# One of the Winograd products of two row pairs made jointly, by seven products of half width

### What is the reference?

```python
x = x + einsum('bct,bcd->bdt', x, weights[conditions])      # 128 x 128 per row
H = einsum('btd,od->bto', x, W)                             # W is 1024 x 1024
xa = einsum('btd,brd->btr', x, A[adapter_idx])              # rank 16
delta = einsum('btr,bor->bto', xa, Bm[adapter_idx]) * scalings[adapter_idx]
x = x + H + delta
```

### What does the change do?

P2 of an even and the following odd pair is made in one go: the two pairs are the two block rows of a left matrix, B21 is cut into 2 x 2 quarters of 256 columns, and seven Winograd products of 256 columns with 2 contraction blocks (`small_product`, six matmuls each) stand in the even pair's stretch. Three of them accumulate in c_ps for the even pair; four go one after the other through half of bank d_ps, and VectorE adds d_ps into m1 or into p2_b after the first three of them (`add_p2`). ScalarE copies two halves to p2_b (`keep_p5`, `keep_p4`); the odd pair takes m1 as its own product plus p2_b (`sum_m1`, on VectorE, in place of ScalarE's copy). GpSimd makes four more left sums per loop (`y_sums`), and each left operand is split as before. Four right-hand sums are made and split once, at the end of the second pair. The odd pair has no P2; `final_z21` stands between P6 and P7 there. The left operands of the products share fewer buffers (`HOME`), the order of ScalarE and VectorE changes, the second input buffer leaves the arena, and the second pair's outputs are ordered anew.

```diff
...
+    PLACE = (0, 1, 2, None, 3, 4, 5)
+    MADE = (1, 2, 0, None, 4, 5, 3)
+
+    HOME = (0, 1, 2, 3, 0, 1, 6)
...
+            def small_product(bank, half, part, cols, right, opens):
+
+                y_hi, y_lo = y_parts(part)
+                for k in range(2):
+                    t = slice(cols * QUARTER + k * C, cols * QUARTER + (k + 1) * C)
+                    for lhs, v in ((y_hi, 0), (y_hi, 1), (y_lo, 0)):
+                        mm = nc.tensor.matmul(bank[:, half * QUARTER:(half + 1) * QUARTER], lhs[:, t], right[:, v, k, :],
+                                              start=opens and k == 0 and v == 0 and lhs is y_hi,
+                                              stop=k == 1 and lhs is y_lo, skip_group_check=True)
+                mm.then_inc(small_done, 1)
...
+            def even_pair(p, i):
+
+                pe.wait_ge(z_lo_ready, 4 * p - 4)
+                product(0, p, 1, lambda: final_z12(p))
+
+                pe.wait_ge(xa_lo_ready, 2 * p)
+                pe.wait_ge(a_loaded, 32 * (p + 2))
+                pe.wait_ge(x_loaded[1], 16 * i)
+                xa_product(0, 1, 0)
+                pe.wait_ge(x_loaded[0], 16 * (i + 1))
+                xa_product(1, 0, 2)
 
                 pe.wait_ge(z_sum_ready, 3 * p)
-                product(1, final_z12 if second else final_z21)
+                product(1, p, 1, lambda: final_z21(p))
+
+                pe.wait_ge(y_lo_ready, 6 * i - 5 + A12_)
+                small_product(d_ps, 0, A12_, 0, w_parts[3][:, :, 0:2, 0:QUARTER], True)
+                pe.wait_ge(y_lo_ready, 6 * i - 5 + S1_)
+                pe.wait_ge(small_lo_ready, 1)
+                small_product(c_ps, 1, S1_, 0, t1_parts, True)
 
                 pe.wait_ge(m1_ready, p + 1)
-                product(2, final_z21 if second else None)
-
-                product(3)
+                product(2, p, 1)
+
+                pe.wait_ge(p2_copied, 2 * i - 1)
+                small_product(c_ps, 0, A12_, 1, w_parts[3][:, :, 2:4, 0:QUARTER], False)
+                pe.wait_ge(y_lo_ready, 6 * i - 5 + S2_)
+                pe.wait_ge(small_lo_ready, 3)
+                pe.wait_ge(p2_added, 3 * i - 2)
+                small_product(d_ps, 0, S2_, 0, t_parts[:, 1, :, :, :], False)
+
+                pe.wait_ge(xa_lo_ready, 2 * p + 2)
+                pe.wait_ge(u2_ready, p + 1)
+                pe.wait_ge(b_sel_loaded[1], 64 * (p + 1))
+                low_rank(a_ps[0], 1, 0)
+                product(4, p, 1)
+
+                pe.wait_ge(y_lo_ready, 6 * i - 5 + S4_)
+                small_product(c_ps, 1, S4_, 0, w_parts[3][:, :, 2:4, QUARTER:2 * QUARTER], False)
+                pe.wait_ge(b_sel_loaded[0], 64 * (p + 1))
+                low_rank(c_ps, 0, 0).then_inc(lr11_done, 1)
+                pe.wait_ge(y_lo_ready, 6 * i - 5 + S3_)
+                pe.wait_ge(p2_added, 3 * i - 1)
+                small_product(d_ps, 0, S3_, 0, t_parts[:, 0, :, :, :], False)
+
+                pe.wait_ge(m5_ready, p + 1)
+                product(5, p, 1)
+
+                pe.wait_ge(y_lo_ready, 6 * i - 5 + A22_)
+                pe.wait_ge(small_lo_ready, 4)
+                pe.wait_ge(p2_added, 3 * i)
+                small_product(d_ps, 0, A22_, 0, n_parts[:, :, :, :], False)
+                low_rank(b_ps, 0, 1).then_inc(lr12_done, 1)
+
+                pe.wait_ge(z_sum_ready, 3 * p + 2)
+                low_rank(a_ps[0], 1, 1).then_inc(lr1_done, 1)
+                product(6, p, 1, lambda: final_z11(p))
+                final_z22(p)
+
+            def odd_pair(p, i):
+                pe.wait_ge(z_lo_ready, 4 * p - 4)
+                product(0, p, 0, lambda: final_z12(p))
+                pe.wait_ge(z_sum_ready, 3 * p)
+                product(1, p, 0)
+                pe.wait_ge(m1_ready, p + 1)
+
+                pe.wait_ge(p2_copied, 2 * i)
+                product(2, p, 0)
+
+                final_z21(p)
+
                 pe.wait_ge(xa_lo_ready, 2 * p + 2)
                 pe.wait_ge(b_sel_loaded[0], 64 * (p + 1))
-                low_rank(c_ps, 0, 0).then_inc(lr11_done, 1)
-
+                low_rank(c_ps, 0, 0, opens=True).then_inc(lr11_done, 1)
...
+            def keep_p5(p, i):
+
+                act.wait_ge(small_lo_ready, 4)
+                act.wait_ge(m1_ready, p)
+                act.wait_ge(small_done, 7 * i - 4)
+                nc.scalar.copy(p2_b[:, QUARTER:HALF], c_ps[:, QUARTER:HALF]).then_inc(p2_copied, 1)
+
+            def keep_p4(i):
+                act.wait_ge(small_done, 7 * i + 1)
+                nc.scalar.copy(p2_b[:, 0:QUARTER], d_ps[:, 0:QUARTER]).then_inc(p2_copied, 1)
...
+            def add_p2(i, nth):
+
+                dve.wait_ge(small_done, 7 * i - 6 + (1, 4, 6)[nth])
+                if nth < 2:
+                    dve.wait_ge(m1_ready, 2 * i + 1)
+                else:
+                    dve.wait_ge(p2_copied, 2 * i - 1)
+                dst = (m1[:, 0:QUARTER], m1[:, QUARTER:HALF], p2_b[:, QUARTER:HALF])[nth]
+                nc.vector.tensor_tensor(dst, d_ps[:, 0:QUARTER], dst, ALU.add).then_inc(p2_added, 1)
+
+            def sum_m1(p, i):
+
+                dve.wait_ge(prod_done, 6 * p - 5)
+                dve.wait_ge(p2_copied, 2 * i)
+                dve.wait_ge(p2_added, 3 * i)
+                nc.vector.tensor_tensor(m1[:, :], a_ps[1][:, :], p2_b[:, :], ALU.add).then_inc(m1_ready, 1)
...
+            def even_pair(p, i):
+                bank = a_ps[0]
+                z_low(p - 1, Z21, a_ps[1])
+                x_low(6, p, 1)
+                y_low(A12_, i)
                 out_copy(p - 1, Z12)
-                if not last:
-                    x_low(0, p + 1, 1 - slot)
-                xa_low(p, 1 - slot)
+                y_low(S1_, i)
+                x_low(4, p, 1)
+                xa_low(p, 0)
                 out_copy(p - 1, Z21)
-                if not last:
-                    x_low(1, p + 1, 1 - slot)
+                y_low(S2_, i)
+                x_low(5, p, 1)
+                add_p2(i, 0)
+                y_low(S4_, i)
+                y_low(S3_, i)
+                x_low(2, p + 1, 0)
+                add_p2(i, 1)
+                y_low(A22_, i)
+                x_low(0, p + 1, 0)
+                z_sum(p, Z11, bank, i=i)
+                add_p2(i, 2)
+                z_sum(p, Z22, bank)
+                z_low(p, Z11, bank)
+                z_low(p, Z22, bank)
+                x_low(1, p + 1, 0)
+                z_sum(p, Z12, bank)
+                z_low(p, Z12, bank)
...
+            def y_sums(i):
...
+                nc.gpsimd.tensor_tensor(s1, a21, a22, ALU.add).then_inc(y_sum_ready, 1)
+                pool.wait_ge(y_sum_ready, 4 * i - 3)
+                nc.gpsimd.tensor_tensor(s2, s1, a11, ALU.subtract).then_inc(y_sum_ready, 1)
+                pool.wait_ge(y_sum_ready, 4 * i - 2)
+                nc.gpsimd.tensor_tensor(s4, a12, s2, ALU.subtract).then_inc(y_sum_ready, 1)
+                nc.gpsimd.tensor_tensor(s3, a11, a21, ALU.subtract).then_inc(y_sum_ready, 1)
...
```

More of the change, by code:

```diff
@@ L41, in bass_cond_then_lora @@
     CHUNKS = ((0, 0), (1, 1), (0, 1), (1, 0))
+    QUARTER = HALF // 2
+    PLACE = (0, 1, 2, None, 3, 4, 5)
+    MADE = (1, 2, 0, None, 4, 5, 3)
+    HOME = (0, 1, 2, 3, 0, 1, 6)
+    OWN = tuple(range(NPROD))
+    A12_, S1_, S2_, S4_, S3_, A22_ = range(1, 7)
     Z11, Z22, Z12, Z21 = range(4)
@@ L58, in bass_cond_then_lora @@
         x_raw0 = sb("x_raw0", [P, 2, K * C], F32)
-        arena = sb("arena", [P, 9216], F32)
+        with nc.sbuf_tensor("arena", [P, 9216], F32) as arena:
+            pass
+        out_a = sb("out_a", [P, 2, HALF], F32)
+        t_parts = sb("t_parts", [P, 2, 2, 2, QUARTER], F32R)
+        out_b = sb("out_b", [P, 2, HALF], F32)
+        n_parts = sb("n_parts", [P, 2, 2, QUARTER], F32R)
+        x_raw1 = sb("x_raw1", [P, 2, K * C], F32)
+        y_sum = sb("y_sum", [P, 4, QUARTER], F32)
+        p2_b = sb("p2_b", [P, HALF], F32)
+        y_a22 = sb("y_a22", [P, 2, QUARTER], F32R)
         m1 = sb("m1", [P, HALF], F32)
@@ L80, in bass_cond_then_lora, with quarter, y_parts, y_raw @@
         B11, B12, B22, B21 = (arena[:, 1024 + 2048 * q:1024 + 2048 * (q + 1)] for q in range(4))
-        T1 = T2 = B11
+        T1 = T2 = N4 = B11
         T3 = B12
-        N4 = B21
-        x_raw = (x_raw0[:, :, :], B22.rearrange("p (b t) -> p b t", b=2))
-        out_sb = [arena[:, 512 * c:512 * (c + 1)] for c in range(4)]
+        x_raw = (x_raw0[:, :, :], x_raw1[:, :, :])
+        out_sb = [out_a[:, 0, :], out_a[:, 1, :], out_b[:, 0, :], out_b[:, 1, :]]
+        def quarter(r, c):
+            return B21.rearrange("p (k o) -> p k o", k=KH)[:, 2 * r:2 * r + 2, c * QUARTER:(c + 1) * QUARTER]
+        B11_, B12_, B21_, B22_ = quarter(0, 0), quarter(0, 1), quarter(1, 0), quarter(1, 1)
+        T1_, T3_, T2_, N4_ = B11_, B12_, B22_, B21_
+        t1_parts = w_parts[3][:, :, 0:2, QUARTER:2 * QUARTER]
+        SMALL_RIGHT = ((T1_, t1_parts), (T3_, t_parts[:, 0, :, :, :]), (T2_, t_parts[:, 1, :, :, :]),
```

(195 more changed lines are left out.)

221 lines of the change are left out of this document (116 added, 105 removed).

### What did one profiled run look like?

How to read it: one execution, slowest core, us unless ns; L and a number is a source line. 1 busy time by engine, 2 the same in 40 slices (tenths; PEclk the granted TensorE clock), 3 DMA queues, 4 the chain that set the end, 5 groups by cost and what they waited for, 6 DMA issues and landing times.

```text
span 1540.5 us, 29256 instructions
## 1 busy us (share of the span) xinstructions
PE 1530.0 (99%) x8491; PEld 1258.8 (82%) x8491; DVE 883.1 (57%) x1172; ACT 630.1 (41%) x1232; POOL 461.7 (30%) x459
## 2 busy tenths in 40 slices
PE   9899999999999999999999999999999999999998
PEld 7688888888888888888888888888888888888887
DVE  7865555655655545556465565565554555655554
ACT  5544434434334444344443343433444434434332
POOL 5432232322332323323223232232232332322320
PEclk9999999999999999999999999999999999999999
DMA  8544445445445454454444544544545445444442
GB/s 289 184 139 150 136 149 168 140 144 159 142 150 164 139 163 119 150 182 135 150 132 149 172 140 143 158 140 155 158 143 166 119 150 180 136 150 129 148 149 82
DMA packets 119360, 232.99 MB, mean 151 GB/s; under 512 B 17842, under 2 KB 50612, under 8 KB 119348
## 3 DMA queue, kind: packets, MB, share of 16 engines
q1 hardware_dynamic: 118772, 231.81, 48.4%
q10 hardware_dynamic: 576, 1.05, 0.2%
HBM read 164.10 MB, written 68.68 MB: 151 GB/s over the span
## 4 chain that ended last, share of the span: by engine, by line
PE 96%; DVE 2%; DMA 1%; issue 1%; ACT 0%; POOL 0%; SPq 0%; ACTq 0%; DVEq 0%; POOLq 0%
PE a_ps L305 44%; PE b_ps L305 22%; PE c_ps L305 11%; PE xa_ps L314 4%; PE out_ps L329 4%; PE out_ps L331 4%; PE out_ps L330 4%; PE a_ps L321 2%; PE b_ps L321 1%; PE c_ps L321 1%; DMA x_raw<-x_t_dram 1%; DVE w_parts L700 0%; DVE z_parts L747 0%; DMA arena<-w_t_dram 0%; DVE arena L706 0%
## 5 line engine op out<-in xcount | busy, mean ns | idle before, releaser
L305 PE MATMUL a_ps<-w_parts,x_hi 128*128 128x512 f32 x2016 | 620.6, 389 | 0.0
L305 PEld LDWEIGHTS a_ps<-w_parts,x_hi 128*128 128x128 f32 x2016 | 378.4, 188 | 78.6
L305 PE MATMUL a_ps<-w_parts,x_lo 128*128 128x512 f32 x1008 | 392.1, 389 | 0.0
L305 PE MATMUL b_ps<-w_parts,x_hi 128*128 128x512 f32 x1008 | 314.4, 393 | 1.8 <-DVE u L740 1.8
L723 DVE TENSOR_TENSOR x_lo<-x_sum,x_hi 128x512 fp32r<-128x512 f32 x252 | 191.5, 761 | 115.7 <-ACT x_hi L524 115.6
L305 PEld LDWEIGHTS b_ps<-w_parts,x_hi 128*128 128x128 f32 x1008 | 186.7, 188 | 45.6 <-issue 6.1
L305 PEld LDWEIGHTS a_ps<-w_parts,x_lo 128*128 128x128 f32 x1008 | 189.2, 188 | 39.3
L305 PE MATMUL b_ps<-w_parts,x_lo 128*128 128x512 f32 x504 | 196.1, 389 | 0.0
L538 ACT CAST z_parts<-m 128x512 fp32r<-128x512 f32 x128 | 79.6, 622 | 275.8 <-DVE m L740 275.7
L897 POOL TENSOR_TENSOR wc_lo<-wc_raw,wc_hi 128x256 fp32r<-128x256 f32 x64 | 48.2, 753 | 467.0 <-ACT wc_hi L573 467.0
L740 DVE TENSOR_TENSOR m<-c_ps,m 128x512 f32<-128x512 f32 x64 | 44.3, 692 | 214.5 <-PE c_ps L321 214.5
(11 more groups left out here) (83 smaller groups left out, 1873.9 us busy)
## 6 DMA issues: line engine op xcount, KB each, us to landing
b_sel<-b_scratch SPq DMA_DIRECT2D x512, 128.0 KB, 2.7
out_dram<-arena SPq DMA_DIRECT2D x256, 256.0 KB, 2.8
x_raw<-x_t_dram SPq DMA_DIRECT2D x32, 1024.0 KB, 5.9
arena<-x_t_dram SPq DMA_DIRECT2D x31, 1024.0 KB, 4.9
a_sel<-a_t_dram SPq DMA_DIRECT2D x128, 128.0 KB, 5.0
wc_raw<-cond_w_dram SPq DMA_DIRECT2D x128, 64.0 KB, 2.8
arena<-w_t_dram SPq DMA_DIRECT2D x2, 1024.0 KB, 9.1
arena<-w_t_dram ACTq DMA_DIRECT2D x4, 256.0 KB, 4.9
```

The lines of the kernel that those rows point to most:

```text
L305: mm = nc.tensor.matmul(bank[:, :], lhs[s][:, t], w_parts[s][:, v, k, :], start=OPENS[s] and k == 0 and v == 0 and lhs is x_hi, stop=k == ...
```

### How long did it take before?

| | value |
|---|---|
| median of three runs | 1542.53 us (1542.19 to 1542.61) |
| profiled execution, its own time | 1542.34 us |
| span of the profile | 1540.5 us |
| PE (TensorE matmul) busy | 1530.0 us, 99%, 8491 instructions |
| PEld (TensorE weight load) busy | 1258.8 us, 82% |
| DVE (VectorE) busy | 883.1 us, 57%, 1172 instructions |
| ACT (ScalarE) busy | 630.1 us, 41%, 1232 instructions |
| POOL (GpSimd) busy | 461.7 us, 30%, 459 instructions |
| chain that ended last | PE 96%, DVE 2%, DMA 1%, issue 1% |

### What happened to the run time?

The kernel needs nearly the same time, 0.19% less.

The changed kernel takes 1539.11 us (median of 22 runs; before 1542.34 us in as many). The ratio is 0.9981, 95% interval 0.9975 to 0.9987: 0.2% faster, 3.2 us where 12.5 us were forecast (1542.53 to 1530), and outside the range of 1524 to 1539 us by 0.1 us. In 6 of the 22 runs, the profiled one (1540.92 us) among them, the mean granted clock of TensorE was 0.997 and the time 1540.76 to 1541.23 us; in the others it was 0.999 or 1.0 and the time 1538.51 to 1539.56 us.

The account below looks back on a forecast made before the run. The prediction took TensorE to bound the loop. Saving 0.45 us in each of 31 loops gives 14 us, less 2 us at the start, so from 1542.53 us to 1530 us, range 1524 to 1539 us.

Parts of the forecast that it names:

- The bound: Loop over two pairs: TensorE limits it, busy 142.00 of 142.00 us; other engines count only if they make it wait.
- the feared rival: In the loop, three VectorE adds each keep TensorE 0.35 us: 1.05 us lost against 0.45, 1561 us; slower had chance 0.09.
- The price of a narrow matmul: In the loop's small products, each 256-column matmul costs an estimated 0.119 us, so 42 cost 5.00 us.
- the price of what surrounds them: Around the loop's narrow matmuls, only small stalls were expected, with no size given.
- the loop's gain: Per loop, 24 wide matmuls (5.45 us) give way to 42 narrow (5.00 us): 0.45 us saved, 14 us over 31 loops.
- small stalls: Small waits expected besides the matmul costs, given no size of their own.
- The start: Before the loop, splitting four right-hand sums was to cost up to 2 us more.
- Faster: Whole kernel: the outcome that the change shortens its time, given chance 0.84, against same 0.07 and slower 0.09.

### Why was the prediction wrong: right in direction, four times too large?

**The bound: right.** The prediction put TensorE as the limit of the loop, before and after. In the changed kernel its matmuls wait once after 100 us, for 0.8 us, as before the change, and the feared rival, VectorE's three half adds holding TensorE, did not come: no wait for them is in the list of waits.

**The price of a narrow matmul: right, in part by luck.** It was put at 0.119 us: half of a wide one's 0.227 and a fixed cost that no row gave; the warm-up's weight loads, one every 0.12 us, stood beside other matmuls and showed only that this pace is possible. Measured: six in 0.72 us, 0.120 each, 0.1192 on average. So 42 of them take 5.01 us for 24 x 0.2267 = 5.44 us of wide ones, and 0.43 us per loop is saved at this point.

**The step that failed: the price of what surrounds them.** The prediction took the whole difference between 24 wide and 42 narrow matmuls, 0.45 us, as the loop's gain; for the loop it named "small stalls" and gave them no price, and the 2 us that it took off were for the start. The loop became 0.213 us shorter (47.440 to 47.227), 6.6 us in 31 loops instead of 14. The returns from narrow to wide matmuls took 0.153 us of the 0.433 and a new wait 0.067; over 31 loops these are 4.7 and 2.1 us of the 9 us that the forecast missed, and the start, below, is 1.4 more.

- *The return from narrow to wide.* Behind a run of narrow matmuls the next wide ones stand on average 235, 236, 230, 233 and 229 ns apart instead of 226.7. The small products stand in five runs, so that 0.153 us per loop goes here (0.433 - 0.213 - 0.067, and the same when the distances are added up), 4.7 us in all: 27 to 28 ns at each of three returns, 7 at one to a single wide matmul, and 63 at the one into product 5. That the narrow matmuls do it, and not the new waits or the other engines' traffic, is shown by two runs. With the same columns in 21 matmuls of 512 columns in place of 42 of 256 (half of the contraction rows left out), all waits and all work of the other engines kept, every distance behind them was 227 ns, product 5 included, the loop took 46.83 us and the kernel 1526.84 us. With 24 narrow matmuls in place of the 12 wide ones of P2 in the kernel before, without any new wait, the distances came up behind each run, 27 ns in all, and the kernel took 1553.63 us instead of 1542.52. Spreading the latter over three runs per pair cost another 2.0 us, 0.017 us per return. Why the return into product 5 costs 63 ns and not 27 stays open; no run isolates it, and it is the only one behind six narrow matmuls, one wide and six narrow.
- *A new wait.* The odd pair lost its P2, which had covered ScalarE's copy of u2 out of the bank behind product 2. Now three matmuls by the condition matrix and one low-rank matmul stand there, 4 x 0.227 = 0.91 us, and a weight load waits 0.2 us in each of 31 loops. Only 0.046 us of it reaches the matmuls, with 0.021 us of slow restart behind it: 0.067 us per loop, 2.1 us in all. This is read from the trace; no run took it away.

So the main cause of the small gain: the joint product saves an eighth of P2's columns, 1536 of 12288 per loop, but in matmuls of half the width, whose weight loads double in number. The same columns in wide matmuls would take 21 x 0.2267 = 4.76 us; as 42 narrow ones they take 5.01 us and 0.15 us more at the returns. So of the 0.68 us that an eighth fewer columns is worth in wide matmuls (3 x 0.2267), 0.40 goes to narrowness; width and number of weight loads changed together in these runs, and which of the two costs it is not told apart. The kernel with wide matmuls is 12.3 us faster than the changed one (1539.11 - 1526.84); 31 x 0.40 is 12.4.

**The start: mis-sized.** It was put at 2 us, for splitting four right-hand sums. It cost 3.4 us where the clock stayed up (the first loop's xa product at 70.89 us in the kernel with wide matmuls, whose start is the same, against 67.52 before) and 5.15 us in the profiled execution of the changed kernel. Not the splits cost it but the sums: GpSimd makes them in 6.79 us, and beside them three of VectorE's splits took 1.76 to 1.77 us in place of 0.68 and TensorE waited. Without the four sums, splits kept, the loop began at 67.60 us and the kernel took 1535.72 us, 3.4 us less. The Trainium skill, "SBUF — State Buffer", section "Who interferes with whom", says that a VectorE instruction with two SBUF inputs contends with a GpSimd instruction that reads SBUF; the trace agrees, 1.77 against 0.68 us, and the sum that takes one input from PSUM stayed at 0.68.

**The sum.** 3.4 us later start, 31 x 0.213 = 6.6 us in the loop: 3.2 us gained, which is what was measured (1542.34 to 1539.11).

**Range and chances.** "Faster" was given 0.84, and the kernel was faster, by 0.2%; the range of 1524 to 1539 us ended 0.1 us short. Its upper end left 9 us above the forecast of 1530 for everything that the sum did not hold, while a loss of 0.1 us per loop is worth 3.1 us by itself; 0.22 us were lost.

### What carries over to other kernels?

On an engine that hardly ever waits, compare a faster algorithm by matmuls and not by columns: here halving the width cost 6 ns per narrow matmul (0.1192 against 0.2267 / 2 = 0.1133 us) and 7 to 63 ns at each return to wide ones, most often 27, which together ate more than half of what an eighth fewer columns gave. As an estimate from the two steady distances, 226.7 ns at 512 columns and 120 ns at 256, a matmul with its own weight load costs 13.3 ns whatever its width, and 0.417 ns per column. A term per loop below 1% of it still decides when the gain is 1%: read the distance from start to start behind each kind of neighbour, not only in the steady run. And when work moves to an engine that has time, see which engine it then runs beside: sums on GpSimd made the VectorE splits beside them 2.6 times as long (1.77 against 0.68 us).

### What did the hardware show unexpectedly?

- A wide matmul keeps its 226.7 ns only behind other wide ones. Behind a run of narrow ones, behind the xa product and behind a wait alike, the next four or five mostly stand 228 to 236 ns apart (behind one of the returns up to 241); the pattern after the xa product (236, 228, 233, 231, then 227) is in the kernel before too. In the steady run a weight load ends 36 ns ahead of its matmul; in the narrow runs the rows have matmuls start 75 ns ahead of the end that their loads' rows give. What inside the engine makes the return slow is not settled here. The Trainium skill, "TensorE: Matmul & The Clock Gate", section "Back-to-back issue gap", gives N/2.4 + 2.5 ns as the isolated gap of one matmul, without a weight load in it; an estimate from that formula is 109 ns for 256 and 216 ns for 512 columns. These rows have 119 and 227, each with its own weight load.
- After TensorE had been busy for 4.07 of 6.00 us its granted clock was 0.50, the 1.2 GHz level, for about 6.8 us. It came in some executions and not in others: 6 of 22 of the changed kernel have the lower mean clock, and in the kernel with wide matmuls, whose start is the same, the stretch from 66.0 to 72.6 us, behind 3.97 of 6.00 us busy, shows 1.00:

```profile
60.00:66.00 6.00, 3.97 (x15) 2.74 (x16) 6.00 (x6) 0.15 (x1) 5.84 (x4) 1.00 1.02 308
66.00:72.60 6.60, 4.89 (x78) 3.71 (x76) 6.60 (x8) 5.12 (x11) 4.46 (x6) 1.00 0.60 167
```

  The low clock cost 2 us where it came (1540.76 to 1541.23 against 1538.51 to 1539.56 us).
